# The first node layer norm of a graph network: sums of squares in place of statistics, read from two PSUM banks

### What is the reference?

```python
x = _layernorm(x + _L0_gnn_ref(x, W, b, src, dst, 100000))   # concat([x, mean of neighbours]) @ W + b
x = _layernorm(x + _L1_gnn_ref(edge_index, x))               # three propagation steps, averaged
x = _layernorm(x + _L2_gnn_ref(x, W1, b1, W2, b2, W3, b3, edge_index))   # three GCN layers, one propagation
x = _layernorm(x + _L3_gnn_ref(x, edge_attr_3, edge_weight, src, dst, 100000, ...))
```

### What was edited?

Three edits to the z part. ScalarE no longer copies z to SBUF: it writes the squares of z there. VectorE sums these squares over the features by one reduction per group, and the root takes that sum over 128 instead of the variance. The scaling reads z from PSUM, so z stays in its bank until x2 is written; group A's z keeps bank z, group B's goes to bank xT, where x is transposed as well.

```diff
-        z_st = pair_of("z_st", [P, J, 6])
-        z_mv = pair_of("z_mv", [P, J, 2])
+        z_ss = pair_of("z_ss", [P, J])
...
+        z_bank = ("z", "xT")
...
                 def x_to_cols(b):
...
+                    if b == 0:
+                        wait(pe, "x2_rdy", n - 1)
                     wait(pe, "x_T_sb", n - 1)
...
                 def sage(b):
...
-                    wait(pe, "z_sb", n - 1)
+                    wait(pe, "x2_rdy", n - 2)
                     wait(pe, "x_T_sb", n)
-                    by_rows("z", xT[b], w_sage_self[:, :], bias=0).then_inc(s["z_ps"], 1)
+                    by_rows(z_bank[b], xT[b], w_sage_self[:, :], bias=0).then_inc(s["z_ps"], 1)
...
                 def z_rows(b):
                     if part.first:
                         wait(act, "z_ps", n0 + b)
-                        wait(act, "x2_rdy", n0 + b - 2)
-                        f(flat(z_sb[b]), ps["z"][0:P, :], ACT.Copy).then_inc(s["z_sb"], 1)
+                        wait(act, "z_var", n0 + b - 2)
+                        f(flat(z_sb[b]), ps[z_bank[b]][0:P, :], ACT.Square).then_inc(s["z_sb"], 1)
...
-                        f(z_sd[b][:, :], z_mv[b][:, :, 1], ACT.Sqrt, bias=eps_col[0:P, 1:2], scale=A12
+                        f(z_sd[b][:, :], z_ss[b][:, :], ACT.Sqrt, bias=eps_col[0:P, 1:2], scale=A12 / D
...
                 def z_stats(b):
...
-                        q = Steps(dve, s["z_step"], 2 * J - 1, n)
-                        stats(q, z_sb[b], z_st[b], z_mv[b]).then_inc(s["z_var"], 1)
-                        q.end()
+                        wait(dve, "z_std", n - 2)
+                        v.tensor_reduce(z_ss[b][:, :], z_sb[b][:, :, :], AX_X, ALU.add).then_inc(s["z_var"], 1)
...
                 def x2_rows(b):
...
-                        v.tensor_tensor(x2[part.parity][b][:, :, :], z_sb[b][:, :, :], bc(z_rs[b][:, :]), ALU.mult
+                        v.tensor_tensor(x2[part.parity][b][:, :, :], rows(z_bank[b]), bc(z_rs[b][:, :]), ALU.mult
```

More of the change, by code:

```diff
@@ L220, in gnn_kernel @@
             "x_T x_T_sb z_ps z_sb z_var z_std x2_rdy x2_T x2_T_sb h1_ps h1_sb h2_ps h2_sb h3_ps h3_sb h3_used "
-            "u_step z_step z_step2 u_step2 rad_one u_var u_std u_scl x_out_rdy loc1_ps loc1_sb loc2_ps loc2_sb v_rdy "
+            "u_step z_step2 u_step2 rad_one u_var u_std u_scl x_out_rdy loc1_ps loc1_sb loc2_ps loc2_sb v_rdy "
             "e_T e_self_T e_dT_sb scan self_add e_rows e_mean e_ps_free e_var e_std e_rdy e_scaled e_biased e_shift e_w e_vv "
@@ L698, in edge_in @@
                         if r in (3, 6):
-                            wait(pe, "z_sb", last_first[r])
+                            wait(pe, "x2_rdy", last_first[r])
                     if r in (4, 5, 6):
```

### What did one profiled run look like?

How to read it: one execution, slowest core, us unless ns; L and a number is a source line. 1 busy time by engine, 2 the same in 40 slices (tenths; PEclk the granted TensorE clock), 3 DMA queues, 4 the chain that set the end, 5 groups by cost and what they waited for, 6 DMA issues and landing times.

```text
span 4117.6 us, 80158 instructions
## 1 busy us (share of the span) xinstructions
PE 2988.7 (73%) x16150; PEld 2262.4 (55%) x16150; DVE 3178.9 (77%) x10386; ACT 2326.6 (57%) x5908; POOL 2203.9 (54%) x2216
## 2 busy tenths in 40 slices
PE   5988878878878883222588878887999655466665
PEld 5986666656656662221466656664455455455443
DVE  7888888879989996877788878886333488776666
ACT  0007777767767774444689979887444466521111
POOL 1007777745545554555345445553444455477776
PEclk8559999999999995555799999998555555587776
DMA  3326676686666677888555645554444588733332
GB/s 94 93 67 164 188 193 189 191 163 149 147 126 152 147 149 134 162 161 157 137 154 158 164 133 163 159 153 123 128 119 119 143 211 212 182 105 98 98 98 78
DMA packets 793885, 592.85 MB, mean 144 GB/s; under 512 B 87884, under 2 KB 708509, under 8 KB 793804
## 3 DMA queue, kind: packets, MB, share of 16 engines
q1 hardware_dynamic: 723404, 449.52, 39.5%
q0 software_dynamic: 70400, 142.50, 19.0%
HBM read 342.79 MB, written 250.71 MB: 144 GB/s over the span
## 4 chain that ended last, share of the span: by engine, by line
DVE 28%; issue 17%; PE 17%; POOL 15%; ACT 13%; DMA 5%; SPq 2%; DVEq 1%; ACTq 1%; POOLq 0%
POOL g_src L561 8%; POOL g_dst L561 4%; DVE run L1457 4%; ACT x_out L944 3%; ACT e_out L944 3%; DVE z_st L1406 3%; POOL out_dram L615 3%; DMA work<-in_edge_weight_dram 3%; PE ps_e L648 3%; PE ps_h L822 2%; SPq L286 2%; DVE u_st L1406 2%; DVE v_sb L1501 2%; DVE v_sb L1498 2%; PE ps_h L671 2%
## 5 line engine op out<-in xcount | busy, mean ns | idle before, releaser
L561 POOL DMA_INDIRECT g_src<-table,index_slot_or_local x1000 | 978.2, 978 | 907.3 <-PE ps_e L637 499.9
L561 POOL DMA_INDIRECT g_src<-table,index_slot_or_zero x600 | 607.3, 1012 | 535.8 <-PE ps_e L637 313.2
L642 PE MATMUL ps_r<-ident,run 128*125 128x128 f32 x600 | 127.2, 345 | 451.5 <-DVE run L1457 449.0
L1457 DVE TENSOR_TENSOR_SCAN run<-mask,run,ps_e 128x500 f32<-128x500 f32 (+1 forms) x275 | 344.0, 1251 | 139.8 <-PE ps_e L637 114.3
L944 ACT ACTIVATE x_out<-v_sb,u_nb,u_rs 125x128 f32<-125x128 f32 x1000 | 411.5, 494 | 0.0
L561 POOL DMA_INDIRECT g_src<-in_x_dram,index_src x200 | 211.3, 1056 | 334.9 <-PE ps_xT L637 257.2
L642 PEld LDWEIGHTS ps_r<-ident,run 128*125 128x125 f32 x600 | 97.4, 231 | 514.6 <-DVE run L1457 403.7
L637 PE MATMUL ps_e<-ident,g_src 125*128 125x125 f32 x1300 | 237.2, 314 | 138.3 <-DMA g_src<-table,index_slot_or_local 109.4
L637 PEld LDWEIGHTS ps_e<-ident,g_src 125*128 125x128 f32 x1300 | 178.9, 164 | 251.6 <-issue 189.3
L770 PE MATMUL ps_h<-x2T,w_gcn 128*128 128x500 f32 x500 | 263.7, 610 | 51.9 <-ACT x2T L944 37.5
L648 PEld LDWEIGHTS ps_h<-w_gcn,h2T 128*125 128x125 f32 x2000 | 255.0, 192 | 65.8 <-issue 62.8
(11 more groups left out here) (251 smaller groups left out, 8051.1 us busy)
## 6 DMA issues: line engine op xcount, KB each, us to landing
table<-e_out SPq DMA_DIRECT2D x400, 224.0 KB
g_dst<-table SPq DMA_DIRECT2D x300, 224.0 KB
x_in<-in_x_dram SPq DMA_DIRECT2D x200, 224.0 KB
out_dram<-x_out SPq DMA_DIRECT2D x200, 224.0 KB
table<-loc SPq DMA_DIRECT2D x150, 224.0 KB
loc<-table SPq DMA_DIRECT2D x150, 224.0 KB
g_src<-table,index_slot_or_local POOLq DMA_INDIRECT x1000
work<-in_dst_ext_dram SPq DMA_DIRECT2D x50, 250.5 KB
```

Source lines behind the costliest of these rows:

```text
L561: pool.indirect_dma_start(out=dst[:, j, :], out_offset=None, in_=src, in_offset=bass.IndirectOffsetOnAxis(ap=index[:, j:j + 1], axis=0)).t ...
L642: i = nc.tensor.transpose(rows(bank)[:, j, :], src[:, j * P:(j + 1) * P], ident[:, :])
L1457: v.tensor_tensor_scan(run[b][:, :], mask[:, bass.ds(g * C, C)], xT[b][:, :] if r == 0 else ps[e_bank(r, b)][:, 0:C], run[1 - b][:, C - 1: ...
```

### How long did it take before?

| | before |
|---|---|
| median of three runs | 4121.18 us |
| the profiled execution, its own time | 4119.41 us |
| its span in the profile | 4117.6 us |
| VectorE busy | 3178.9 us (77%) |
| TensorE busy | 2988.7 us (73%) |
| ScalarE busy | 2326.6 us (57%) |
| GpSimd busy | 2203.9 us (54%) |
| VectorE busy in 1130 to 1500 us (part of rounds 1 and 2) | 335.38 of 370 us |
| VectorE and ScalarE busy in 2020 to 2500 us (rounds 4 and 5) | 418.07 and 418.75 of 480 us |

### What happened to the run time?

Run time went up by 1.7%.

The changed kernel takes 4190.26 us (median of 4 runs, 4186.53 to 4199.95) against 4120.01 us; the ratio is 1.0173, with a 95% interval of 1.0154 to 1.0192. It is slower by about 70 us, where 75 us less were forecast.

The account below looks back on a forecast made before the run. The prediction took VectorE to nearly set the pace before, and a loop through TensorE, ScalarE and VectorE to hold most pairs after. It counted 0.6 us per pair, 125 times, about 75 us less: 4046 us, range 3985 to 4108.

Parts of the forecast that it names:

- One reduction in place of statistics and aggregates: VectorE's z part: eight instructions holding it some 1.35 us per group become one reduction; about 0.65 us saved per group.
- A loop through transpose, second sage product, squares, sum, root and multiply: Across TensorE, ScalarE and VectorE: a loop closed by the transpose's wait on x2, about 13.1 us, holding most pairs.
- pairs of 13.93 us: Two node groups before the change, from one reading of the second group's z to the next, 902.34 to 916.27.
- the 12.6 us that VectorE alone would allow: Pair length after the change if VectorE's work alone set the pace: about 12.6 us, below the loop's 13.1.
- A gain of 0.6 us per pair, times 125: All five rounds with node work: 0.6 us saved per pair, 125 times, about 75 us.
- The price of a late transpose: TensorE's transpose of the next pair's x waits for the second x2, starting some 1.3 us later with work behind it.
- The strongest way to the other side: ScalarE's fixed order and the late transpose stretch the loop to 14.5 us: about 4195 us; slower by over 0.2%: 0.12.

### Why was the prediction wrong?

**The main cause of the 70 us is TensorE's clock behind a new wait.** With group B's z held in the bank of the transposed x, TensorE waits in each pair of rounds 4 and 5 until VectorE has written group B's x2. In a pair of round 4 it idled 2.87 us at a stretch, the granted clock of the 6 us behind it was 0.50, that is 1.2 GHz, and the h1 product that takes 1.00 us at full clock took 1.88. Round 4 grew from 393.3 to 438.8 us. With the wait on x2 kept and the idle time filled by two more sets of products, the clock held at 1.00, round 4 took 398.7 us, and the kernel 4127.5 us, level with the kernel before run beside it (4127.95). With group B's x2 scaled from the squares, so that TensorE waits only for ScalarE's reading of the bank, round 4 took 393.0 us and the kernel 4116.0 us. The kernel before with the second bank and the wait alone took 4180.0 us and its round 4 411.4 us, with a granted clock of 0.97. So the wait alone makes less than half of the loss of round 4; with VectorE's shorter work beside it TensorE idles longer, and the clock falls more. Why it idles longer stays open.

The Trainium skill describes such a pattern in "TensorE: Matmul & The Clock Gate", section "HAM oscillation — how this bites in real kernels", for a wait for a transfer: the wait comes back in every turn of a loop, the clock falls each time, and the next turn starts slow. This trace agrees, with a wait for another engine: 0.89 of full speed on average over 360 us with some 20 such waits, where it was 1.00 before.

By rounds: 145 us lie between the forecast and the result, and about 125 of them in rounds 4 and 5, where some 30 us of gain were counted and 94.7 us were lost. Step by step:

- *One reduction in place of statistics and aggregates, 0.65 us less VectorE work per group.* Right. The reduction took 685 ns where 674 was assumed. Statistics and aggregates were busy for 311.8 us in 250 groups, with 26.1 us of pauses before the aggregates, and the reductions for 171.3: 0.67 us less per group. VectorE's busy time as a whole fell by 107 us.
- *A loop through transpose, second sage product, squares, sum, root and multiply, 13.1 us long, holding most pairs.* The length came out near in rounds 1 and 2, from which it was worked out; that the loop holds them did not. (Its terms add up to 12.0 to 13.5 us, and of the 0.8 us between 13.1 and 13.93 the forecast counted 0.6.) Round 1 went from 340.4 to 324.6 us, so its pairs of 13.93 us became 13.3 on average (13.93 x 324.6 / 340.4), and the two rounds together took 28.5 us less. But the kernel with two more sets of products in rounds 4 and 5, which has the same text in rounds 1 and 2, gained only 13.7 us there (331.4 and 332.8 us). And with the wait on x2 taken away these rounds took 329.9 and 333.5 us, no less than with it, so the near value owes something to luck. With the wait gone TensorE waited for x from the DMA instead, 21.2 us from 865 to 1175 us in round 1, where it was 1.6 us in the kernel before. What holds these rounds was not tested. Part of what is missing to the 12.6 us that VectorE alone would allow is another new wait for transfers, of VectorE. It stands among the waits of VectorE from 700 to 1500 us in the changed kernel, and among those of the kernel before it did not:

```profile
DVE e_out L1533 <- DMA table<-e_out: 13.9, 13, 2.6
```

- *A gain of 0.6 us per pair, times 125.* Wrong for 75 of the 125 pairs. One stretch of round 1 stood for all five rounds. In round 0 the pairs were 21 us long, not 14 (512.5 us for 25 of them), and the saving on VectorE did not move them: 513.9 us after. What sets their pace was not tested. In rounds 4 and 5 VectorE and ScalarE were equally busy (418 of 480 us each), and the root of group B stands in ScalarE's list behind 1.1 us of e and 0.7 us of h2T. (The e here are the scaled edge rows, h2T the second activation.) The 1.35 us of statistics fitted under that. In the kernel before, the aggregates (0.38 us from 2200.23) end within h2T, and the root starts as h2T ends:

```profile
2200.11 0.69 ACT L944 ACTIVATE h2T<-ps_h,b_col 128x500 f32<-128x500 f32 x1
...
2200.23 0.38 DVE L1409 BATCH_NORM_AGGREGATE z_mv<-z_st 125x2 f32<-125x6 f32 x4
...
2200.67 0.32 ACT L944 ACTIVATE z_sd<-z_mv,eps_col 125x4 f32<-125x4 f32 x1
```

  A reduction of 0.7 us that ends sooner only waits for ScalarE: with the long wait taken away and the saving kept, round 4 took 393.0 us against 393.3. When the root was also moved ahead of h2T, it took 386.7 us; the same exchange in the kernel before made round 4 longer, 396.8 us.
- *The price of a late transpose: it starts some 1.3 us later, and the work behind it moves along.* This is the step that failed and that turned the gain into a loss. The sum counted TensorE's products at the length they have at full clock. In round 4 the new wait leaves TensorE idle 2.8 us per pair, and the clock falls behind it to 1.2 GHz, at which the h1 product takes 1.88 us and not 1.00: 40 of the 45.5 us that round 4 lost come back when the idle time is filled (438.8 to 398.7).
- *The strongest way to the other side, 4195 us by a loop stretched to 14.5 us.* The time came out near by luck: the pairs of round 1 did not grow, and the loss sits in rounds 4 and 5, by the clock.

### What carries over to other kernels?

A wait that leaves TensorE one long pause per turn of a loop has to be priced with the clock: look at how long TensorE will idle at a stretch, and at what the products behind it cost at half speed. A saving on one engine is to be priced in each stage by itself, by what stands next to it in the other engines' lists; here the same 1.3 us per pair were worth 0.3 to 0.6 in rounds 1 and 2 (13.7 and 28.5 us in two traces, over 50 pairs) and nothing in round 0, nor in rounds 4 and 5 once the long wait was gone. Before a buffer is shared, ask who is held until its last reader is done: the copy in SBUF that looked like waste let the bank go early.

### What did the runs show of the hardware that was not expected?

In round 4 of the changed kernel TensorE idled for 2.8 us once in a pair, and the granted clock was 0.89 over 360 us; behind one idle time of 2.87 us it was 0.50, 1.2 GHz, from 2316 to 2322 us. With the wait alone the idle time was 2.3 us and the clock 0.97; with waits of at most 1.0 us, in the kernel before, it was 1.00. And two sets of products whose result is thrown away, about 2 us of TensorE's time in each pair of two rounds, made the whole kernel 1.7% faster than without them (ratio to the kernel before 1.0001 and 1.0173).
